# Gated delta rule: triangle inverse in 32-wide blocks, second tile solved without the first tile's state

## Chip, cores and metric

One Trainium2 chip, 8 cores. Each core computes one of the 8 batch elements (256 tokens of 128 features) with the same program and exchanges nothing with the others. The metric is the device time in microseconds of the slowest core, median of several runs.

## What is computed

A decoder of two layers with a post-norm after each part. Layer 0: linear attention with 64 heads of 64, cross attention with 16 heads, 8 experts (top 2). Layer 1: the gated delta rule below, a linear cross attention on prefix sums, 8 gated experts (top 2) and a shared one. The change lies in the delta rule of layer 1 and in the order around it:

```python
def step(S, inp):
    qt, kt, vt, bt, gt = inp
    S = S * jnp.exp(gt)[..., None, None]
    u = bt[..., None] * (vt - jnp.einsum('bhk,bhkv->bhv', kt, S))
    S = S + jnp.einsum('bhk,bhv->bhkv', kt, u)
    ot = jnp.einsum('bhk,bhkv->bhv', qt, S)
    return (S, ot)
```

Four heads, keys of 24 and values of 48 features, 256 steps; everything is float32.

## The kernel before

The 256 tokens are two tiles of 128 rows, one token to a partition. The recurrence is solved tile by tile: within a tile the vectors `u` are the solution of a unit triangular system whose matrix holds products of keys, weighted by decays.

The program is made of strands: `F` (attention of layer 0 with its projections), `X` and `P` (keys and values of the two cross attentions, `P` with the prefix sums and, in step `ratio`, their reciprocal), `C0`, `C1` (layer 0 from the cross attention on), `D` (projections and gates of the delta rule), `S0`, `S1` (delta rule of each tile) and `T0`, `T1` (the rest of layer 1, called the tail here, with the expert layer as its end). Each strand has a generator per engine, cut into steps. `ORDER` says how many steps of which strand come next, and every engine's queue is filled in that one order. Queues are in order, so a step that waits holds up all that stands behind it on its engine. Semaphores tie the engines together; the loads of ScalarE's function tables are written out by `table`, which loads only where the set changes.

In `S`: step `gm` exponentiates the decays (`d_E`, 128 x 512) and masks them, `decay` transposes keys and queries, `kk` multiplies keys by keys and queries (`kk` products, L995) into `d_L` (the two 64-wide diagonal blocks), `d_La` (the block below) and `d_A` (for the output). The inverse of each 64-wide block is built over 6 levels (`LEVELS`): GpSimd masks one level out of `d_L` into `d_Bm` (L1260), TensorE multiplies it with the inverse so far (L1009), ScalarE copies to `d_P` (L1106), TensorE multiplies from both sides (L1020, L1021), VectorE subtracts from `d_X` (L1199). Blocks sit at partitions 0 to 63 and 64 to 127, so two products run side by side in the array. Steps `u`, `u2`, `u3` solve the first half, carry it over with `d_La`, and solve the second half (L1029, L1037); `o` gives the output. Tile 0's state `d_st` then enters tile 1 in step `state` of `S0`: two products with keys and queries (L1056, L1057), scaled by the decay from the tile's start; one part is subtracted from tile 1's right-hand side `d_r` (L1233) before tile 1's solve, the other added to its output.

A tail begins with a square on ScalarE (L1349), goes through the gated norm, the output projection, a norm, the linear cross attention and a norm, and then 10 experts (8 and a shared one in two parts): two pairs of products (L1320), a bias on ScalarE, bias and product on VectorE, `Silu` on ScalarE, the product back (L1338). Hidden values of tile 0 stay in two PSUM banks of its own; tile 1's alternate between its own and tile 0's, so that tile 1's second expert waits for tile 0's last.

## Time and profile before

| | us |
|---|---|
| median of 3 runs | 267.95 (267.75 to 269.39) |
| the profiled execution, its own time | 268.72 |
| its span on the slowest core, core 4 | 267.2 |
| spans of the eight cores | 262.0 to 267.2 |

The profile is of one execution on core 4. Matmuls (PE) and weight loads (PEld) are TensorE's, DVE is VectorE, ACT ScalarE, POOL GpSimd. Starts are in us from the first instruction. Many tiles are regions of three large SBUF tensors, so rows name `wqkv_sb`, `v_sb`, `q_sb` or `o_sb`; of the PSUM, tile 0 has `back` and tile 1 `front` in the delta rule and after it. A float32 matmul leaves two records. The granted clock is a share of 2.4 GHz; the lower level, 1.2 GHz, reads 0.50.

### The profile page before, as it was taken

Reading aid. Unit: us, or ns where it says so; the run is one execution under the profiler, and the core shown is the slowest. Engines: PE = TensorE matmul, PEld = TensorE weight load, DVE = VectorE, ACT = ScalarE, POOL = GpSimd, SP = SyncE. Lnnn points to the kernel's source line nnn. Section 1 sums busy time; section 2 is a strip of 40 time slices with the busy share of each in tenths; the row PEclk is TensorE's granted clock in tenths of the full one; section 3 lists DMA queues with packets and bytes.
Section 4 is the critical chain, followed back from the end, with each engine's and each line's share of the span. In section 5 each row is a group of like instructions: output and inputs, shape, how many; then the busy total and the mean of one; then the engine's idle time right before and its main releaser. Section 6 shows DMA issues by size and latency. Waiting matters only on the chain.

```text
span 267.2 us, 7724 instructions; the slowest of 8 cores (262.0 to 267.2 us)
## 1 busy us (share of the span) xinstructions
PE 204.2 (76%) x3004; PEld 176.4 (66%) x3004; DVE 132.7 (50%) x362; ACT 83.7 (31%) x202; POOL 33.1 (12%) x45
## 2 busy tenths in 40 slices
PE   2998998934778895877999349598968579775991
PEld 1887998824667773765897235387856468675990
DVE  3683333240426446342465477863563455555473
ACT  1001222311210000426654055722120146846550
POOL 0000010020323001000000112453120200010000
PEclk9999999995999998699999675989995559979798
DMA  6999999992000000000068100000000000000000
GB/s 153 306 305 261 337 189 247 279 204 59 2 5 2 5 2 0 4 4 2 0 216 301 75 0 0 4 1 6 2 0 2 0 1 2 0 1 1 2 0 22
DMA packets 4995, 20.08 MB, mean 75 GB/s; under 512 B 480, under 2 KB 1376, under 8 KB 4576
## 3 DMA queue, kind: packets, MB, share of 16 engines
q1 hardware_dynamic: 4816, 19.45, 26.1%
q8 instruction: 25, 0.41, 0.7%
q10 hardware_dynamic: 144, 0.13, 0.1%
q14 instruction: 10, 0.08, 0.1%
HBM read 19.45 MB, written 0.13 MB: 73 GB/s over the span
## 4 chain that ended last, share of the span: by engine, by line
PE 56%; DVE 18%; issue 13%; ACT 6%; POOL 2%; DMA 1%; DVEq 1%; POOLq 0%; ACTq 0%
PE front L387 11%; PE front L378 6%; PE back L1320 5%; PE front L418 4%; PE front L404 2%; DVE nmax L829 2%; ACT L327 2%; PE back L1009 2%; PE back L732 1%; PE back L750 1%; DMA x_inT<-in_xT 1%; PE front L1338 1%; DVE q_sb L1464 1%; DVE res L944 1%; PE back L1338 1%
## 5 line engine op out<-in xcount | busy, mean ns | idle before, releaser
L387 PE MATMUL front<-x_inT,wqkv_sb 128*64 128x128 f32 x512 | 29.4, 274 | 1.9 <-DVE ksum L482 1.0
L387 PEld LDWEIGHTS front<-x_inT,wqkv_sb 128*64 128x64 f32 x512 | 28.0, 137 | 3.6 <-issue 3.1
L1320 PE MATMUL back<-xT,v_sb 128*128 128x128 f32 x120 | 21.0, 324 | 1.9 <-DVE q_sb L1464 1.1
L437 ACT ACTIVATE v_sb<-front 128x1024 f32<-128x1024 f32 x8 | 8.4, 1051 | 41.2 <-PE front L387 41.2
L544 POOL TENSOR_TENSOR mv<-mv,mhalf 128x1 f32<-128x1 f32 x12 | 6.6, 548 | 114.0 <-DVE mv L540 114.0
L1320 PEld LDWEIGHTS back<-xT,v_sb 128*128 128x128 f32 x120 | 18.5, 230 | 3.1 <-issue 2.5
L404 PE MATMUL front<-v_sb,q_sb 64*64 64x66 f32 x512 | 11.5, 240 | 11.3 <-issue 8.1
L378 PE MATMUL front<-x_inT,wqkv_sb 128*128 128x256 f32 x64 | 15.9, 415 | 5.2 <-DMA x_inT<-in_xT 5.2
L487 DVE SCALAR_TENSOR_TENSOR q_sb<-front,ksum 128x1024 f32<-128x1024 f32 x8 | 9.8, 1224 | 20.2 <-PE front L387 20.2
L404 PEld LDWEIGHTS front<-v_sb,q_sb 64*64 64x64 f32 x512 | 10.5, 153 | 12.5 <-issue 12.5
L378 PEld LDWEIGHTS front<-x_inT,wqkv_sb 128*128 128x128 f32 x64 | 13.4, 212 | 7.3 <-issue 5.2
L327 ACT ACT_TABLE_LOAD x10 | 12.8, 1283 | 1.7 <-PEq L1676 1.5
L1464 DVE SCALAR_TENSOR_TENSOR q_sb<-back,small_sb,q_sb 128x128 f32<-128x128 f32 x30 | 9.1, 345 | 7.1 <-PE back L1320 4.3
L1384 ACT ACTIVATE q_sb<-back,small_sb 128x128 f32<-128x128 f32 x30 | 9.4, 363 | 9.6 <-PE back L1320 9.6
L477 DVE SCALAR_TENSOR_TENSOR f_h<-front,f_h 128x512 f32<-128x512 f32 x15 | 10.4, 692 | 3.9 <-PE front L378 3.7
L1338 PE MATMUL front<-v_sb,q_sb 128*128 128x128 f32 x40 | 6.9, 299 | 4.2 <-ACT q_sb L1401 4.2
L418 PE MATMUL front<-wqkv_sb,o_sb 64*64 64x128 f32 x256 | 8.8, 271 | 1.3 <-issue 0.7
L1260 POOL TENSOR_TENSOR wqkv_sb<-wqkv_sb,small_sb 128x256 f32<-128x256 f32 x12 | 8.6, 731 | 9.2 <-PE front L1009 4.2
L445 ACT ACTIVATE f_h<-front 128x660 f32<-128x660 f32 (+1 forms) x4 | 3.1, 776 | 18.7 <-PE front L404 18.7
L1338 PEld LDWEIGHTS front<-v_sb,q_sb 128*128 128x128 f32 x40 | 5.7, 205 | 4.9 <-issue 4.7
L418 PEld LDWEIGHTS front<-wqkv_sb,o_sb 64*64 64x64 f32 x256 | 7.3, 133 | 2.0 <-issue 1.9
L1401 ACT ACTIVATE q_sb<-q_sb 128x256 f32<-128x256 f32 x20 | 8.1, 412 | 1.5 <-DVE q_sb L1464 1.5
(353 smaller groups left out, 419.7 us busy)
## 6 DMA issues: line engine op xcount, KB each, us to landing
wqkv_sb<-in_w_qkv SPq DMA_DIRECT2D x4, 1024.0 KB, 15.6
wqkv_sb<-in_w_o SPq DMA_DIRECT2D x8, 512.0 KB, 11.2
v_sb<-in_g_w SPq DMA_DIRECT2D x1, 3840.0 KB, 15.6
wqkv_sb<-in_w_qkv SPq DMA_DIRECT2D x8, 256.0 KB, 6.6
wqkv_sb<-in_f_w SPq DMA_DIRECT2D x1, 2048.0 KB, 21.3
small_sb<-in_small SPq DMA_DIRECT2D x1, 1519.0 KB, 27.6
small_sb<-in_small SPq DMA_DIRECT2D x1, 836.0 KB, 22.9
x_inT<-in_xT ACTq DMA_DIRECT2D x1, 128.0 KB, 3.9
```

The costliest lines, as they stand in the source:

```text
L327: nc.scalar.preload_act_table_set(name)
L378: mm = nc.tensor.matmul(fb[m % 4][:, k * S:(k + 1) * S], wqkv_sb[:, 0, (2 * m + k) * P:(2 * m + k + 1) * P], x_inT[:, :], start=True, stop ...
L387: mm = nc.tensor.matmul(double[half * HALF:(half + 1) * HALF, i // 4, (i % 4) * P:(i % 4 + 1) * P], wqkv_sb[:, w, (8 * m + i) * HA:(8 * m ...
L404: mm = nc.tensor.matmul(double[ch * HALF:(ch + 1) * HALF, h, k * VW:(k + 1) * VW], q_sb[rows, u, :], v_sb[rows, u, :], start=True, stop=True)
L418: mm = nc.tensor.matmul(double[jh * HALF:(jh + 1) * HALF, ch, 0:D], outs[t][rows, jh * (HA // 2) + j, :], wo_sb[rows, jh * (HA // 2) + j, ...
L477: ins = nc.vector.scalar_tensor_tensor(acc, bank[:, :], 0.0, acc, ALU.max, ALU.add)
L487: ins = nc.vector.scalar_tensor_tensor(q_sb[:, :, 8 * m:8 * m + 8], double[:, :, :].rearrange("p b (i u) -> p u (b i)", u=P), 0.0, ksum[:, ...
L1260: nc.gpsimd.tensor_tensor(d_Bm[:, t, l % 2], d_L[:, t], c("levels")[:, half(l)].unsqueeze(1).to_broadcast([P, HD, HALF]), ALU.mult).then_i ...
L1320: mm = nc.tensor.matmul(hidden_bank(t, e, w)[:, tile(kf)], g_sb[:, w, a:a + P], xT[:, tile(t)], start=True, stop=True)
L1338: mm = nc.tensor.matmul(bank[2 + place[0]][:, tile(place[1])], hs[:, t, j % 2, kf, :], g_sb[:, 2, a:a + P], start=(kf == 0 and j <= E), st ...
L1384: ins = nc.scalar.activation(h1s[:, t, e % 2, kf, :], hidden_bank(t, e, 0)[:, tile(kf)], ACT.Identity, bias=b1[:, n:n + 1])
L1464: ins = nc.vector.scalar_tensor_tensor(h1s[:, t, e % 2, kf, :], hidden_bank(t, e, 1)[:, tile(kf)], b3[:, n:n + 1], h1s[:, t, e % 2, kf, :] ...
```

## The change

- Levels 0 to 4 of the inverse work on four 32-wide diagonal blocks at partitions 0, 32, 64 and 96 (`d_X`, `d_Bm`, `d_P` halve in width, the products double in number); level 5 joins two of them to a 64-wide one, `d_XT`.
- The products for the narrow blocks and their decays (`d_E32`) are computed apart. `d_E`'s mask, `d_La` and `d_A` are multiplied on GpSimd between the level masks, after plain copies out of PSUM on ScalarE. The gates' `Silu` with its two table loads moves from step `kk` of tile 1 to its level 2.
- Tile 1's system is solved for 48 + 24 columns a head: its own values, and its decayed keys. The state then enters by one product with corrected queries (steps `mix` and `state` of `S1`), added to the output.
- In the second expert layer each tile keeps its own two banks.
- `ORDER` is new as a whole: both tiles' levels, tails and experts alternate, `P:ratio` comes after the gates, some steps of the front change places.
- The constants shrink by 190 columns.

```diff
@@ -143,7 +143,7 @@
...
     "D": ["proj", "gates"],
-    "S": ["gm", "decay", "kk"] + ["level", "level2"] * LEVELS + ["u", "u2", "u3", "o", "state"],
@@ -152,11 +152,12 @@
...
 ORDER = """
-    F:38 X:1 F:7 X:1 F:13 C0:1 F:1 C0:1 F:1 C0:1 F:3 C0:1 C1:2 C0:2 C1:1 C0:1 C1:1 C0:1 C1:2 C0:2 C1:1 C0:1 C1:1
-    C0:4 C1:1 C0:2 C1:1 C0:1 C1:3 C0:3 C1:1 C0:2 C1:1 C0:1 C1:2 C0:1 C1:5 C0:1 C1:4 C0:1 C1:1 D:1 P:4 D:1 S0:1 S1:1
-    S0:1 S1:1 S0:3 S1:1 S0:3 S1:2 S0:1 S1:1 S0:2 S1:1 S0:3 S1:1 S0:1 S1:1 S0:1 S1:1 S0:2 S1:1 S0:2 S1:1 T0:2 S1:2
-    T0:2 S1:1 T0:2 S1:1 T0:1 S1:1 T0:1 S1:1 T0:4 S1:1 T1:1 T0:1 T1:1 T0:2 T1:2 T0:1 T1:1 T0:1 T1:1 T0:2 T1:1 T0:1
-    T1:1 T0:1 T1:2 T0:1 T1:1 S1:1 T1:1 T0:2 T1:4 T0:1 T1:1 T0:1 T1:2 T0:1 T1:8 T0:1 T1:1 T0:1 T1:1
+    F:38 X:1 F:1 X:1 F:18 C0:1 F:2 C0:1 F:1 C0:1 F:2 C0:1 C1:1 F:1 C0:1 C1:1 C0:1 C1:1 C0:1 C1:1 C0:1 C1:2 C0:2
+    C1:1 C0:2 C1:1 C0:4 C1:1 C0:1 C1:1 C0:1 C1:3 C0:2 C1:1 C0:1 C1:1 C0:2 C1:2 C0:1 C1:1 C0:1 C1:3 C0:1 C1:2 C0:1
+    C1:4 D:1 P:3 D:1 S0:2 S1:2 P:1 S0:1 S1:1 S0:3 S1:1 S0:1 S1:2 S0:1 S1:1 S0:1 S1:1 S0:2 S1:1 S0:1 S1:1 S0:1 S1:1
+    S0:1 S1:2 S0:1 S1:1 S0:1 S1:1 S0:1 S1:1 S0:1 S1:2 S0:1 S1:1 T0:3 S1:2 T0:2 T1:2 T0:1 T1:2 T0:2 T1:1 T0:1 T1:1
+    T0:1 T1:1 S0:1 T0:2 T1:2 T0:1 T1:1 T0:1 T1:1 T0:1 T1:1 T0:1 T1:1 S0:1 T0:1 T1:3 T0:1 T1:1 T0:1 T1:1 T0:1 T1:1
+    T0:1 T1:1 T0:1 T1:1 T0:1 T1:1 T0:1 T1:1 T0:1 T1:1 T0:2 T1:3 T0:1 T1:2 T0:1
 """
@@ -966,96 +971,135 @@
...
+        def s_banks(t):
+
+            return banks[t][(2, 3)[t]], banks[t][(3, 2)[t]]
+
...
             if t:
                 pe.wait_ge(sem["pkv_copied"], 1)
+                pe.wait_ge(sem["conv_done"], 2)
+            else:
+                pe.wait_ge(sem["wd_ready"], 1)
             pe.wait_ge(tsem["prep_dve"][t], 1)
+            if t:
+                nc.tensor.matmul(narrow[:, 2 * P:2 * P + HD], c("upper"), d_sm[:, 5, t, 0:HD], start=True, stop=True)
+            for pair in range(2):
+                for g in groups:
+                    mm = nc.tensor.matmul(narrow[quarter(g), tile(pair)], c("strict")[:, quarter(g)], d_G[:, t, :, quarter(g ^ pair)],
+                                          start=True, stop=True)
+            mm.then_inc(tsem["prep_psum"][t], 1)
...
             pe.wait_ge(sem["kqb_ready"], t + 1)
-            if t:
-                nc.tensor.matmul(bank[1][:, 3 * P:3 * P + HD], c("upper"), d_sm[:, 5, t, 0:HD], start=True, stop=True)
...
-            pe.wait_ge(tsem["prep_act"][t], 2)
-            if t == 0:
-                pe.wait_ge(sem["wd_ready"], 1)
+            if t:
+                pe.wait_ge(sem["gate_silu"], 1)
+                pe.wait_ge(sem["cum_exp"], 1)
+            else:
                 pe.wait_ge(sem["kqb_ready"], NT)
-            else:
-                pe.wait_ge(sem["cum_exp"], 1)
-                pe.wait_ge(sem["conv_done"], 2)
-                pe.wait_ge(sem["gate_silu"], 1)
+            pe.wait_ge(tsem["prep_act"][t], 3)
+            for pair in range(2):
+                for g in groups:
+                    for h in range(HD):
+                        at = 2 * P + pair * QUARTER
+                        nc.tensor.matmul(bank[h][quarter(g), at:at + QUARTER], d_kqT[quarter(h), t, 0, quarter(g)],
+                                         d_kqT[quarter(h), t, 2, quarter(g ^ pair)], start=True, stop=True)
             for h in range(HD):
-                rows = slice(h * DKP, (h + 1) * DKP)
-                nc.tensor.matmul(bank[h][:, 0:2 * P], d_kqT[rows, t, 0, :], d_kqT[rows, t, 1:3, :], start=True,
+                nc.tensor.matmul(bank[h][half(0), 2 * P + HALF:3 * P], d_kqT[quarter(h), t, 0, half(0)], d_kqT[quarter(h), t, 2, half(1)],
+                                 start=True, stop=True)
+            for h in range(HD):
+                nc.tensor.matmul(bank[h][:, tile(3)], d_kqT[quarter(h), t, 0, :], d_kqT[quarter(h), t, 1, :], start=True,
                                  stop=True).then_inc(tsem["kk_psum"][t], 1)
...
-                pe.wait_ge(tsem["bm_ready"][t], l + 1)
+                if l < LEVELS - 1:
+                    pe.wait_ge(tsem["bm_ready"][t], l + 1)
                 if l == 0:
-                    pe.wait_ge(tsem["ma_ready"][t], 2)
-                for g in range(2):
+                    pe.wait_ge(tsem["prep_act"][t], 5)
...
                     for h in range(HD // 2):
-                        for b in range(2):
-                            rhs = d_X[half(b), t, g, 0, h, :] if l else c("ident")[half(b), half(b)]
-                            mm = nc.tensor.matmul(bank[3 * g][half(b), half(h)], d_Bm[half(b), t, l % 2, 2 * g + h, :], rhs,
-                                                  start=True, stop=True)
+                        for g in groups if l < LEVELS - 1 else (0, 2):
+                            if l == 0:
+                                mm = nc.tensor.matmul(place[quarter(g), quarter(h)], d_Bm[quarter(g), t, 0, 2 * pair + h, :],
+                                                      ident[quarter(g), quarter(g)], start=True, stop=True)
+                            elif l < LEVELS - 1:
+                                mm = nc.tensor.matmul(place[quarter(g), quarter(h)], d_Bm[quarter(g), t, l % 2, 2 * pair + h, :],
+                                                      d_X[quarter(g), t, pair, 0, h, :], start=True, stop=True)
+                            else:
+                                mm = nc.tensor.matmul(place[quarter(g + 1), quarter(h)], d_L[quarter(g), t, 1, 2 * pair + h, :],
+                                                      d_X[quarter(g), t, pair, 0, h, :], start=True, stop=True)
...
                                 if l < LEVELS - 1:
-                                    nc.tensor.matmul(bank[1 + g][half(b), half(h)], xT_block, p_block, start=True, stop=True)
-                                mm = nc.tensor.matmul(bank[1 + g][half(b), half(2 + h)], p_block, xT_block, start=True, stop=True)
+                                    nc.tensor.matmul(place[quarter(g), quarter(h)], xT_block, p_block, start=True, stop=True)
+                                    mm = nc.tensor.matmul(place[quarter(g), quarter(2 + h)], p_block, xT_block, start=True, stop=True)
+                                else:
+                                    nc.tensor.matmul(place[quarter(g - 1), quarter(h)], p_block, xT_block, start=True, stop=True)
+                                    mm = nc.tensor.matmul(place[quarter(g), quarter(h)], ident[quarter(g), quarter(g)], xT_block, start=True,
+                                                          stop=True)
@@ -1083,31 +1127,48 @@
...
+            spare, narrow = s_banks(t)
             table(EXP_SET)
             act.wait_ge(tsem["prep_psum"][t], 1)
+            nc.scalar.activation(d_E32[:, t].rearrange("p a h t -> p (a h t)"), narrow[:, 0:2 * P], ACT.Exp).then_inc(tsem["prep_act"][t], 1)
+            if t:
+                nc.scalar.activation(d_sm[:, 6, 0, 0:HD], narrow[:, 2 * P:2 * P + HD], ACT.Exp).then_inc(sem["cum_exp"], 1)
+            act.wait_ge(tsem["prep_psum"][t], 2)
             nc.scalar.activation(d_E[:, t].rearrange("p h t -> p (h t)"), bank[0][:, :], ACT.Exp).then_inc(tsem["prep_act"][t], 1)
...
             yield "decay"
-            if t:
-                table(SILU_SET)
+            gates = d_gs.rearrange("p t h v -> p (t h v)")
+            four = (back, front)[t]
+            if t == 0:
                 act.wait_ge(sem["g_psum"], 1)
-                nc.scalar.activation(d_gs.rearrange("p t h v -> p (t h v)"), fb[3][:, 0:NT * VD], ACT.Silu).then_inc(sem["gate_silu"], 1)
-                table(EXP_SET)
+                nc.scalar.activation(gates, fb[3][:, 0:NT * VD], ACT.Copy).then_inc(sem["gate_silu"], 1)
+            act.wait_ge(tsem["kk_psum"][t], HD)
+            act.wait_ge(tsem["ma_ready"][t], 1)
+            nc.scalar.activation(d_La[half(0), t], four[half(0), :, 2 * P + HALF:3 * P], ACT.Copy).then_inc(tsem["prep_act"][t], 1)
+            nc.scalar.activation(d_A[:, t], four[:, :, tile(3)], ACT.Copy).then_inc(tsem["prep_act"][t], 1)
             yield "kk"
             for l in range(LEVELS):
+                if t and l == 2:
+                    table(SILU_SET)
+                    act.wait_ge(sem["gate_silu"], 1)
+                    nc.scalar.activation(gates, gates, ACT.Silu).then_inc(sem["gate_silu"], 1)
+                    table(EXP_SET)
@@ -1166,71 +1227,75 @@
...
-            dve.wait_ge(tsem["prep_dve"][t], 2)
+            four = (back, front)[t]
...
-            four = (back, front)[t]
-            for b in range(2):
-                ins = nc.vector.tensor_tensor(d_L[half(b), t], four[half(b), :, P + b * HALF:P + (b + 1) * HALF], d_E[half(b), t, :, half(b)],
-                                              ALU.mult)
-            ins.then_inc(tsem["ma_ready"][t], 1)
-            nc.vector.tensor_tensor(d_La[half(0), t], four[half(0), :, P + HALF:2 * P], d_E[half(0), t, :, half(1)], ALU.mult)
-            nc.vector.tensor_tensor(d_A[:, t], four[:, :, 0:P], d_E[:, t], ALU.mult).then_inc(tsem["ma_ready"][t], 1)
+            nc.vector.tensor_tensor(d_L[:, t], four[:, :, 2 * P:2 * P + HALF].rearrange("p h (a t) -> p a h t", a=2), d_E32[:, t],
+                                    ALU.mult).then_inc(tsem["ma_ready"][t], 1)
             yield "kk"
...
+                if l == LEVELS - 1:
+                    for pair in range(2):
+                        dve.wait_ge(tsem["x_updated"][t], 2 * (l - 1) + pair + 1)
+                        ins = nc.vector.tensor_scalar(d_XT[:, t, 2 * pair:2 * pair + 2, quarter(0)], d_X[:, t, pair, 1], c("sides")[:, 1:2], None,
+                                                      ALU.mult)
+                    chain(ins)
...
+                        if l < LEVELS - 1:
+                            xs = d_X[:, t, pair].rearrange("p a h t -> p (a h t)")
+                            nc.vector.tensor_tensor(xs, xs, bank[1 - pair][:, 0:P], ALU.subtract).then_inc(tsem["x_updated"][t], 1)
+                        else:
+                            nc.vector.tensor_scalar(d_XT[:, t, 2 * pair:2 * pair + 2, quarter(1)],
+                                                    bank[1 - pair][:, half(0)].rearrange("p (h t) -> p h t", h=HD // 2), c("sides")[:, 0:1], None,
+                                                    ALU.mult).then_inc(tsem["x_updated"][t], 1)
...
             if t:
+                both = by_head(bank[1][:, 0:wide])
+                dve.wait_ge(sem["kd_ready"], 2)
                 dve.wait_ge(tsem["o_psum"][t], 1)
-                nc.vector.tensor_tensor(of, bank[1][:, 0:VD], d_t[:, 1].rearrange("p h v -> p (h v)"), ALU.add).then_inc(tsem["tail_dve"][t], 1)
+                nc.vector.tensor_tensor(kqb[:, 1, 1, :, 0:DK], kqb[:, 1, 1, :, 0:DK], both[:, :, DV:], ALU.subtract).then_inc(sem["kd_ready"], 1)
+                chain(nc.vector.tensor_copy(d_o[:, t], both[:, :, 0:DV]))
...
-            if t == 0:
+            yield "mix"
+            if t:
                 dve.wait_ge(sem["ks_psum"], 1)
-                dve.wait_ge(sem["cum_exp"], 1)
-                for a in range(2):
-                    ins = nc.vector.tensor_tensor(d_t[:, a], bank[2][:, a * VD:(a + 1) * VD].rearrange("p (h v) -> p h v", v=DV),
-                                                  d_sm[:, 6, 0, 0:HD].unsqueeze(2).to_broadcast([P, HD, DV]), ALU.mult)
-                chain(ins)
-                nc.vector.tensor_tensor(d_r[:, 1], d_r[:, 1], d_t[:, 0], ALU.subtract).then_inc(sem["r_ready"], 1)
+                nc.vector.tensor_tensor(d_o[:, t], d_o[:, t], by_head(bank[3][:, 0:VD]), ALU.add).then_inc(tsem["tail_dve"][t], 1)
@@ -1239,34 +1304,51 @@
...
-            if t == 0:
-                gps.wait_ge(tsem["prep_dve"][0], 2)
-                gps.wait_ge(sem["kqb_ready"], 1)
-                nc.gpsimd.tensor_tensor(d_kh, kqb[:, t, 0], d_E[:, t, :, P - 1].unsqueeze(2).to_broadcast([P, HD, DKP]),
-                                        ALU.mult).then_inc(sem["kh_ready"], 1)
+            if t:
+                cum = d_sm[:, 6, 0, 0:HD].unsqueeze(2).to_broadcast([P, HD, DK])
+                gps.wait_ge(sem["kqb_ready"], NT)
+                gps.wait_ge(tsem["prep_psum"][1], 3)
+                gps.wait_ge(sem["cum_exp"], 1)
+                nc.gpsimd.tensor_tensor(d_r[1][:, :, DV:], kqb[:, 1, 2, :, 0:DK], cum, ALU.mult).then_inc(sem["kd_ready"], 1)
+                nc.gpsimd.tensor_tensor(kqb[:, 1, 1, :, 0:DK], kqb[:, 1, 1, :, 0:DK], cum, ALU.mult).then_inc(sem["kd_ready"], 1)
             yield "decay"
-            if t:
-                gps.wait_ge(sem["gate_silu"], 1)
-                nc.gpsimd.tensor_tensor(d_gs.rearrange("p t h v -> p (t h) v"), d_gs.rearrange("p t h v -> p (t h) v"),
-                                        c("d_gn").unsqueeze(1).to_broadcast([P, NT * HD, DV]), ALU.mult).then_inc(sem["gate_scaled"], 1)
             yield "kk"
...
-                                        ALU.mult).then_inc(tsem["bm_ready"][t], 1)
...
                 yield "level"
+                if l == 0 and t == 0:
+                    gps.wait_ge(tsem["prep_act"][t], 2)
+                    nc.gpsimd.tensor_tensor(d_kh, kqb[:, t, 0], d_E[:, t, :, P - 1].unsqueeze(2).to_broadcast([P, HD, DKP]),
+                                            ALU.mult).then_inc(sem["kh_ready"], 1)
+                elif l == 1:
+                    gps.wait_ge(tsem["prep_act"][t], 4)
+                    nc.gpsimd.tensor_tensor(d_La[half(0), t], d_La[half(0), t], d_E[half(0), t, :, half(1)], ALU.mult).then_inc(tsem["ma_ready"][t], 1)
+                elif l == 2:
+                    gps.wait_ge(tsem["ma_ready"][t], 2)
+                    nc.gpsimd.tensor_tensor(d_E[:, t], d_E[:, t], up, ALU.mult).then_inc(tsem["prep_dve"][t], 1)
+                elif l == 3:
+                    gps.wait_ge(tsem["prep_act"][t], 5)
+                    gps.wait_ge(tsem["prep_dve"][t], 2)
+                    nc.gpsimd.tensor_tensor(d_A[:, t], d_A[:, t], d_E[:, t], ALU.mult).then_inc(tsem["ma_ready"][t], 1)
+                elif l == LEVELS - 1 and t:
+                    gps.wait_ge(sem["gate_silu"], 2)
+                    nc.gpsimd.tensor_tensor(d_gs.rearrange("p t h v -> p (t h) v"), d_gs.rearrange("p t h v -> p (t h) v"),
+                                            c("d_gn").unsqueeze(1).to_broadcast([P, NT * HD, DV]), ALU.mult).then_inc(sem["gate_scaled"], 1)
                 yield "level2"
-            yield from ("u", "u2", "u3", "o", "state")
...
         def hidden_bank(t, e, w):
 
-            return banks[t * (1 - e % 2)][w]
+            return banks[t][w]
@@ -1309,12 +1392,8 @@
...
                         read = tsem[("h1_ready", "prod_ready")[w]]
-                        if t == 0 and e:
-                            pe.wait_ge(read[0], e)
-                        elif e == 1:
-                            pe.wait_ge(read[0], E + NSH)
-                        elif e:
-                            pe.wait_ge(read[1], e - 1)
+                        if e:
+                            pe.wait_ge(read[t], e)
```

## Rows read from the trace of the kernel before

**Rows 1.** page, busy times, then shares of the chain that ended last

```profile
PE 204.2 (76%) x3004; PEld 176.4 (66%) x3004; DVE 132.7 (50%) x362; ACT 83.7 (31%) x202; POOL 33.1 (12%) x45
...
PE 56%; DVE 18%; issue 13%; ACT 6%; POOL 2%; DMA 1%; DVEq 1%; POOLq 0%; ACTq 0%
```

**Rows 2.** windows: us; PE, PEld, DVE, ACT, POOL busy (x); PEclk, DMA share, GB/s

```profile
0.00:151.40 151.40, 118.09 (x2127) 103.53 (x2127) 66.44 (x147) 36.56 (x74) 14.31 (x18) 0.95 0.47 131
151.40:168.00 16.60, 12.63 (x31) 7.69 (x31) 12.11 (x30) 8.05 (x19) 2.62 (x3) 0.66 0.00 0
203.30:213.10 9.80, 5.83 (x30) 4.75 (x30) 4.40 (x15) 1.23 (x4) 1.27 (x3) 0.50 0.00 0
213.10:262.50 49.40, 39.70 (x263) 36.36 (x263) 26.99 (x109) 27.64 (x76) 3.25 (x6) 0.85 0.01 1
```

**Rows 3.** timeline of TensorE, delta rule: start us, us, engine line

```profile
172.09 0.68 PE L1009 MATMUL back<-small_sb,wqkv_sb 64*64 64x64 f32 x16 [2.27 <-DVE wqkv_sb L1181]
...
185.22 0.45 PE L1009 MATMUL back<-wqkv_sb 64*64 64x64 f32 x8
...
198.44 0.68 PE L1009 MATMUL front<-wqkv_sb 64*64 64x64 f32 x16 [2.02 <-POOL wqkv_sb L1260]
...
201.83 1.08 PE L1029 MATMUL front<-wqkv_sb 64*64 64x48 f32 x8
```

**Rows 4.** timeline of ScalarE and VectorE, table load to tails

```profile
169.85 1.28 ACT L327 ACT_TABLE_LOAD   x1
...
193.66 0.36 DVE L1224 COPY wqkv_sb<-back 128x192 f32<-128x192 f32 x1 [0.47 <-PE back L1049]
...
195.24 0.36 ACT L1349 ACTIVATE wqkv_sb<-wqkv_sb 128x192 f32<-128x192 f32 x1
195.25 0.36 DVE L1233 TENSOR_TENSOR wqkv_sb<-wqkv_sb,o_sb 128x192 f32<-128x192 f32 x1
...
211.68 0.36 ACT L1349 ACTIVATE wqkv_sb<-wqkv_sb 128x192 f32<-128x192 f32 x1 [3.67 <-DVE wqkv_sb L1219]
```

**Rows 5.** timeline of TensorE, second expert layer

```profile
213.48 2.05 PE L1320 MATMUL back<-xT,v_sb 128*128 128x128 f32 x8
...
220.92 1.16 PE L1320 MATMUL back<-xT,v_sb 128*128 128x128 f32 x8
...
240.36 1.14 PE L1320 MATMUL front<-xT,v_sb 128*128 128x128 f32 x8
...
246.87 0.68 PE L1338 MATMUL front<-v_sb,q_sb 128*128 128x128 f32 x4 [3.13 <-ACT q_sb L1401]
...
261.64 0.68 PE L1338 MATMUL front<-v_sb,q_sb 128*128 128x128 f32 x4 [0.83 <-ACT q_sb L1401]
```

**Rows 6.** timeline of VectorE and TensorE ahead of the delta rule

```profile
102.28 0.35 DVE L548 TENSOR_SCALAR res<-res,mv 128x128 f32<-128x128 f32 x1 [0.80 <-POOL mv L544]
...
159.75 0.99 PE L958 MATMUL front<-small_sb,wqkv_sb 128*128 128x8 f32 x4 [3.41 <-ACT wqkv_sb L1066]
...
160.88 0.63 DVE L632 TENSOR_TENSOR_SCAN p_ratio<-one,qpad 128x256 f32<-128x256 f32 x1
```

**Rows 7.** windows of TensorE alone: level products; then L404 alone

```profile
181.00:182.50 1.50, 1.50 (x58) 1.00 0.06 16
...
54.90:56.50 1.60, 1.57 (x96) 1.00 1.00 210
```

**Rows 8.** groups by line and form, 168 to 213 us: updates of `d_X`

```profile
L1199 DVE TENSOR_TENSOR wqkv_sb<-wqkv_sb,back 128x256 f32<-128x256 f32 x8 | 3.3, 419 | 4.1 <-PE back L1021 3.9
```

**Rows 9.** timeline of GpSimd, delta rule

```profile
171.78 0.87 POOL L1250 TENSOR_TENSOR wqkv_sb<-wqkv_sb,small_sb 128x384 f32<-128x384 f32 x1
...
178.11 0.73 POOL L1260 TENSOR_TENSOR wqkv_sb<-wqkv_sb,small_sb 128x256 f32<-128x256 f32 x1 [0.93 <-PE back L1009]
```

**Rows 10.** windows of TensorE for L1320 alone, tile 0, then tile 1

```profile
220.90:235.80 14.90, 9.29 (x56) 0.95 0.01 1
252.20:259.60 7.40, 5.34 (x40) 1.00 0.00 0
```

158 lines of the change are left out of this document (89 added, 69 removed).

## Prediction

> **What bounds the kernel now.** I read the page first. TensorE is busy 76% of the span and VectorE 50%; the chain that ended last lies on TensorE for 56% and in bare issue for 13% [rows 1]. So the bound is TensorE where it is fed, and the way from engine to engine where it isn't. To see which is where I cut the span into stages [rows 2]. Up to 151.4 us TensorE is busy 118.1 of 151.4 us at a granted clock of 0.95. The gates (151.4 to 168) and the stretch from 203.3 to 213.1 stand at 0.66 and 0.50, the latter being the lower level of 1.2 GHz. The experts, 213.1 to 262.5, hold 39.7 us of busy TensorE in 49.4 us.
>
> Then the timelines of the delta rule and the tails, for where each tile is. Tile 0's first inverse level starts at 172.09 and its last at 185.22; tile 1's last level starts at 198.44, after 2.02 us of waiting for GpSimd, and its solve at 201.83 [rows 3]. Tile 0's tail begins at 195.24, tile 1's at 211.68 [rows 4]. Tile 0's experts start at 213.48, tile 1's at 240.36 [rows 5]. So tile 1 trails by 16 us at the tail and by 27 at the experts, and runs most of its experts alone. The time hangs on that. Tile 0's state is not what holds tile 1: the correction of tile 1's `d_r` (L1233) runs at 195.25 [rows 4], 6 us ahead of tile 1's solve. The written order does it, which puts tile 0's tail and experts between tile 1's steps on in-order queues.
>
> **The change, part by part.** Sums go against the profiled span of 267.2 us. Its own run took 268.72, so 1.5 us lie around the span, and it stood 0.8 us over the median of 267.95.
>
> *Order ahead of the delta rule.* VectorE starts its second pair of `nmax` reductions behind a normalization that began at 102.28 [rows 6], though the scores had long been there; now the reductions come first. That takes one normalization with its wait, about 0.7 us, off a chain of reduction, shift and scores. `P:ratio` goes behind the gates: its scan held VectorE until 160.88 + 0.63 = 161.5, while the gate products it then reads were done by 160.7 [rows 6]; 0.6 us. Together −1.3 us. The other moves in the front (`X:values`, cross-attention steps among each other) lie under full TensorE [rows 2] and cost nothing; without that cover each would cost its own 0.3 to 1 us. The parameters shrink by 190 columns, in a transfer that nothing waits for: nothing.
>
> *Preparation of the delta rule.* Off VectorE: the masks of `d_E` and three of four products. Onto TensorE: 8 narrow mask products, and 40 instead of 4 products for `kk` (one matmul is two records). Moved: `P:ratio` stands between the gates and the first `d_L`, a reciprocal and a scan of 0.63 us, and in GpSimd's queue two operations ahead of tile 0's first level mask, for which TensorE then waits. Its cost is what is left when `kk` is done: between 0 (the longer `kk` covers it) and 3 us (reciprocal, scan and two masks-worth of 0.73 us in full). Nearer the first, since `kk` itself now takes some 1.5 us; I take +1.0. ScalarE now copies `d_La` and `d_A` out of PSUM, and level 0 waits for both copies, as it waits today for VectorE's two products of the same sizes: nothing more. Tile 0's first level: 172.1 − 1.3 + 1.0 = 171.8.
>
> *32-wide levels.* Per tile and level the matmuls double, 24 to 48, so 48 to 96 records. No product of 32 rows and 32 columns is in the trace. Pairs of 64-wide tiles ran 58 records in 1.50 us, 26 ns each; four 64-wide tiles side by side, with 66 columns, 96 records in 1.60 us, 17 ns each [rows 7]. Now it is four tiles with half the columns. Bounds: 8 ns (the second row, halved with the columns) and 26 ns (the first, as if nothing were won). Nearest is the second row; I take 12 ns, so 96 records are 1.2 us against 48 × 26 = 1.25: TensorE gains nothing. The copies and updates of half the width do: an update takes 0.42 us now [rows 8], perhaps 0.3 after. Tile 0's levels come every (185.22 − 172.09) / 5 = 2.6 us [rows 3]. I save 0.2 each, −0.8 us over four, and with both tiles in step take a pace of 2.5 us.
>
> *GpSimd.* It takes over the masks of `d_E`, `d_A` and `d_La` of both tiles, queued between the level masks. 256 elements take 0.73 us, 384 take 0.87 [rows 9]: 0.5 us for a new level mask of 128, about 1.2 us for 512 (bounds 1.0 along that slope, 1.5 as twice 256). Ahead of tile 1's last level mask lie 9 × 0.5 + 0.6 + 2 × 0.6 + 4 × 1.2 = 11.1 us, from about 172 to 183, and the pace wants it at 181: 2 us.
>
> *A new wait on ScalarE.* The two table loads around the gates' `Silu`, 1.28 us each [rows 4], lay ahead of the first level, under other work. They move into tile 1's level 2, where tile 1's copies of `d_P` stand behind 3 us of them, and behind those tile 0's copies of level 3, and TensorE's second products. GpSimd catches up meanwhile, so this isn't a sum: both together 2.2 us, bounds 0 and 5.
>
> So tile 0 goes from first level to output in (193.66 + 0.36 − 172.09 [rows 4]) = 21.9 − 0.8 + 2.2 = 23.3 us, and its tail begins at 195.1, as today. Tile 1's follows 2 to 3 us later: its solve is wider (72 columns a head, not 48) and then comes one transpose, copy, product and addition. 211.7 becomes about 198: this is the gain.
>
> *Tails.* From tail to experts tile 0 takes 18.2 us (195.24 to 213.48), nearly one dependent chain; tile 1's steps fit in its gaps: 213.3.
>
> *Experts.* A tile's first two carry two table loads and the gating chain: 213.48 to 220.92 is 7.4 us for tile 0, 240.36 to 246.87 is 6.5 us for tile 1 [rows 5]. The new order puts tile 1's pair behind tile 0's third expert, and ScalarE takes them in turn: 213.3 + 7.4 + 6.5 = 227.2. Then 7 experts of tile 0 and 8 of tile 1 alternate. When TensorE was fed, 40 records, five experts, took 7.40 us, 1.48 each [rows 10]: 15 × 1.48 = 22.2, to 249.4. Trailing products, three of 0.45 us, 250.8. From TensorE's end (261.64 + 0.68 [rows 5]) to the span's are 4.9 us: 255.7.
>
> Run 257.2, median 0.8 less: **256 us**, 12 under 267.95.
>
> **The rivals.**
> *A record has a floor* (the slower side). If a 32-wide record costs 29 ns, a little over today's pair, the four levels' 768 records outgrow the 2.5 us pace, which covers 13 ns each: 768 × 16 = 12.3 us; the 288 others (`kk`, first and last level, taken at 15) 288 × 14 = 4.0. 256 + 16.3 = 272 us. At about 25 ns it eats the whole gain; that is where it decides. For it: nothing 32-wide is in the trace. Against it: 17 ns with four tiles [rows 7]. 0.07.
> The Trainium skill (TensorE: Matmul & The Clock Gate, the question on 56 ns) has start to start never under about 25 ns, however few the columns; an estimate by that figure is 256 + 768 × 12 ns + 288 × 10 ns = 268 us, no gain. The 17 ns of rows 7 speak against it where neighbours stand on different tiles of the array.
>
> *Experts keep a single tile's pace.* Each tile gets single banks, as tile 0 has today: seven experts in 14.90 us with two table loads, (14.9 − 2.6) / 7 = 1.76 us [rows 10]. If alternating doesn't fill that, 15 × 0.28 = 4 us more and, with stalls between tiles, up to 2.13 each and 10 more: 260 to 266. Against: between two turns of a tile lies the other's turn. 0.14.
>
> *GpSimd and ScalarE both in full*: 5 us instead of 2.2, and the preparation at 3: 261 us. 0.15.
>
> *The order gains nothing*: tile 1's tail steps, in in-order queues with tile 0's, delay each other step for step: 267 us. Against: from 203.3 to 213.1 TensorE, busiest of all, works 5.83 of 9.80 us [rows 2]. 0.05.
>
> *Better than charged*: tile 1's gating pair is hidden under tile 0's experts, GpSimd keeps up: 251 us. 0.17.
>
> **How the numbers follow.** The forecast has 0.42. 249 to 264 takes it in with the 251, the 261 and most of the experts' case, 0.86 in all. A difference of 1% (2.7 us) is about what can be told from none. Faster by more: 0.86; within: 0.07 (the order, 0.02 of the experts' case); slower: 0.07.
>
> **What would show it.** The starts of both tails by ScalarE's square (195 and 198); the first expert products (213, about 220); their pace after that (1.48 us); records of level products per us (83 at 12 ns); waits of level products for GpSimd and ScalarE (2 us in all); a granted clock near 0.50 in the tails. The forecast is wrong if both solves end after 200, or if TensorE idles over a tenth of the last 25 us.

## The result: 283 us, slower, and where the time went

| | before | after |
|---|---|---|
| median beside each other, us | 268.67 (267.75 to 269.55, 4 runs) | 282.93 (278.54 to 285.86, 4 runs) |
| ratio, 95% interval | | 1.0389 (1.033 to 1.0448) |
| spans of the eight cores, us | 262.0 to 267.2 | 271.8 to 284.0 |

In two of after's four executions, the profiled one among them, cores 4 and 5 or 4 to 7 had a lower granted clock than the others (0.74 to 0.75, beside some 0.82), so the ratio goes by the two without it, 278.54 and 280.34, and what follows, but for the page of core 4, reads core 0, against core 0 or 4 of before. The page still answers [rows 1]: TensorE's records, its share of the chain, and one row of the table of DMA queues that I had not looked at, before and after.

```profile
PE 225.9 (80%) x3627; PEld 196.1 (69%) x3627; DVE 125.0 (44%) x357; ACT 85.3 (30%) x210; POOL 35.6 (13%) x51
...
q8 instruction: 29, 0.48, 0.7%
...
PE 70%; issue 11%; DVE 10%; ACT 4%; POOL 2%; DMA 1%; DVEq 1%; POOLq 0%; ACTq 0%
```

```profile
q8 instruction: 25, 0.41, 0.7%
```

The windows by stage of after (core 0; columns as in [rows 2]): front, preparation, levels with the solve, tails, experts.

```profile
0.00:148.00 148.00, 118.68 (x2127) 104.83 (x2127) 64.22 (x147) 36.31 (x74) 14.32 (x18) 0.94 0.46 133
148.00:169.00 21.00, 17.34 (x233) 11.36 (x235) 12.39 (x32) 11.26 (x27) 3.98 (x8) 0.68 0.01 2
169.00:206.00 37.00, 25.92 (x990) 23.77 (x991) 13.67 (x41) 8.35 (x26) 11.06 (x17) 0.54 0.02 4
206.00:233.00 27.00, 16.74 (x56) 12.12 (x55) 11.49 (x49) 6.95 (x19) 4.67 (x7) 0.50 0.00 0
233.00:271.80 38.80, 31.31 (x230) 29.36 (x229) 23.13 (x90) 22.45 (x65) 1.56 (x3) 0.90 0.02 5
```

And the timeline's marks, on TensorE (first level, solve, experts of either tile, last product) and on ScalarE (both tails' squares), answering [rows 3 to 5]:

```profile
168.96 0.45 PE L1037 MATMUL back<-small_sb,wqkv_sb 32*32 32x32 f32 x32 [0.16 <-ACT wqkv_sb L1151]
...
195.58 1.05 PE L1069 MATMUL back<-wqkv_sb 64*64 64x48 f32 x8
...
227.88 5.30 PE L1399 MATMUL back<-xT,v_sb 128*128 128x128 f32 x20
...
237.11 4.18 PE L1399 MATMUL front<-xT,v_sb 128*128 128x128 f32 x16
...
266.02 0.68 PE L1417 MATMUL front<-v_sb,q_sb 128*128 128x128 f32 x4 [0.27 <-ACT q_sb L1480]
```

```profile
205.95 0.36 ACT L1428 ACTIVATE wqkv_sb<-wqkv_sb 128x192 f32<-128x192 f32 x1 [10.02 <-DVE wqkv_sb L1293]
...
211.96 0.35 ACT L1428 ACTIVATE wqkv_sb<-wqkv_sb 128x192 f32<-128x192 f32 x1
```

Front and preparation came out as forecast or a little better. Then tile 0 takes 37.0 us from its first level to its tail, not 23.3; tile 1's tail starts at 212.0, not 198. Both tails and the experts take about what was forecast. So the loss is in the levels, where TensorE is busy for only 25.9 of 37.0 us, at a clock of 0.54. Before had 0.93 in the same stage of core 0 (173.3 to 196.8).

The same marks were read on all eight cores of every run. This table has the medians over the cores, in us:

| run | ratio to before (95%) | projections to first level | first level to tail 0 | to tail 1 | tail 1 to end |
|---|---|---|---|---|---|
| before | 1 | 20.7 | 23.6 | 40.1 | 54.3 |
| forecast for after | 0.955 | | 23.3 | 26.2 | 57.7 |
| after | 1.0389 (1.033 to 1.0448) | 21.0 | 37.4 | 43.5 | 60.1 |
| after_again | 1.0229 (1.0139 to 1.032) | 21.0 | 37.4 | 43.4 | 60.2 |
| order_alone | 1.0255 (1.0165 to 1.0346) | 24.0 | 25.3 | 38.9 | 60.5 |
| old_order | 1.0496 (1.0432 to 1.056) | 22.6 | 33.1 | 53.0 | 54.4 |
| fill_levels | 1.0819 (1.0749 to 1.0888) | 21.5 | 50.3 | 57.1 | 60.4 |
| fill_all | 1.0741 (1.0621 to 1.0861) | 21.5 | 49.0 | 55.9 | 59.3 |
| one_record | 0.9962 (0.99 to 1.0023) | 21.5 | 27.9 | 33.9 | 60.5 |
| split64 | 1.1329 (1.1182 to 1.1477) | 20.8 | 56.2 | 75.8 | 55.5 |
| front_only | 1.0029 (0.9971 to 1.0087) | 21.7 | 23.9 | 40.2 | 54.8 |
| shift | 1.0724 (1.0662 to 1.0786) | 29.0 | 40.6 | 46.6 | 59.9 |
| one_record_old | 1.02 (1.0161 to 1.024) | 22.5 | 24.5 | 44.2 | 54.7 |
| one_record_64 | 0.9952 (0.9909 to 0.9996) | 20.9 | 23.0 | 39.4 | 54.7 |
| fill_tails | 0.9996 (0.9957 to 1.0035) | 21.8 | 28.0 | 34.0 | 60.7 |
| narrow8 | 1.0275 (1.0159 to 1.0392) | 21.1 | 37.1 | 43.1 | 60.3 |
| silu_early | none, few comparable runs | 22.7 | 28.1 | 34.1 | 60.3 |
| masks_dve | none, few comparable runs | 22.9 | 26.0 | 32.0 | 60.4 |
| one_record_64_new | 1.017 (1.0074 to 1.0266) | 23.8 | 21.8 | 35.4 | 60.5 |
| masks_only | 0.9893 (0.9857 to 0.993) | 21.5 | 26.1 | 32.1 | 59.8 |
| masks_kk | 0.9892 (0.9837 to 0.9948) | 21.5 | 25.8 | 31.8 | 60.4 |

Each ratio is against the kernel before on the same chip; on the chips of the experiments that one took 276 to 278 us. front_only, which has before's delta rule, shows where most of the 8 us more lie there: its projections start at 156.6 us (median of the cores), not at 150.4, and its stages behind them are those of before to 1.0 us.

### The profile page after: what moved, and what is told of

Its sections match the earlier page's. It is cut to its first block, busy times and chain, and to the rows that moved or that the text cites. A ratio compares the mean times of both kernels' runs of the same rounds, so it can differ in the third digit from the quotient of the medians.

```text
span 284.0 us, 9001 instructions; the slowest of 8 cores (271.8 to 284.0 us)
## 1 busy us (share of the span) xinstructions
PE 225.9 (80%) x3627; PEld 196.1 (69%) x3627; DVE 125.0 (44%) x357; ACT 85.3 (30%) x210; POOL 35.6 (13%) x51
## 4 chain that ended last, share of the span: by engine, by line
PE 70%; issue 11%; DVE 10%; ACT 4%; POOL 2%; DMA 1%; DVEq 1%; POOLq 0%; ACTq 0%
PE front L392 12%; PE front L383 6%; PE front L423 6%; PE front L1399 4%; PE back L1399 3%; PE front L409 3%; PE back L1417 2%; PE back L755 2%; PE back L737 2%; PE front L737 2%; DMA x_inT<-in_xT 1%; PE front L755 1%; DVE nmax L834 1%; PE front L1417 1%; PE front L708 1%
## 5 line engine op out<-in xcount | busy, mean ns | idle before, releaser
L392 PE MATMUL front<-x_inT,wqkv_sb 128*64 128x128 f32 x512 | 34.1, 306 | 1.0 <-DVE ksum L487 1.0
L392 PEld LDWEIGHTS front<-x_inT,wqkv_sb 128*64 128x64 f32 x512 | 33.5, 157 | 1.8 <-issue 1.8
L1399 PE MATMUL back<-xT,v_sb 128*128 128x128 f32 x80 | 13.7, 321 | 1.7 <-DVE q_sb L1543 1.7
L1399 PEld LDWEIGHTS back<-xT,v_sb 128*128 128x128 f32 x80 | 12.3, 230 | 2.5 <-issue 2.5
L1399 PE MATMUL front<-xT,v_sb 128*128 128x128 f32 x80 | 13.1, 311 | 0.2
L1399 PEld LDWEIGHTS front<-xT,v_sb 128*128 128x128 f32 x80 | 11.6, 219 | 0.8 <-issue 0.8
L423 PE MATMUL front<-wqkv_sb,q_sb 64*64 64x128 f32 x256 | 9.5, 305 | 0.3 <-issue 0.3
L423 PEld LDWEIGHTS front<-wqkv_sb,q_sb 64*64 64x64 f32 x256 | 8.4, 152 | 1.2 <-issue 0.9
L1543 DVE SCALAR_TENSOR_TENSOR q_sb<-back,small_sb,q_sb 128x128 f32<-128x128 f32 x20 | 6.1, 344 | 5.5 <-ACT q_sb L1463 4.0
L532 POOL TENSOR_TENSOR o_sb<-f_h,rnorm 128x640 f32<-128x640 f32 (+1 forms) x2 | 4.2, 2112 | 31.8 <-DVE rnorm L500 31.8
```

The costliest lines, as they stand in the source:

```text
L392: mm = nc.tensor.matmul(double[half * HALF:(half + 1) * HALF, i // 4, (i % 4) * P:(i % 4 + 1) * P], wqkv_sb[:, w, (8 * m + i) * HA:(8 * m ...
L423: mm = nc.tensor.matmul(double[jh * HALF:(jh + 1) * HALF, ch, 0:D], outs[t][rows, jh * (HA // 2) + j, :], wo_sb[rows, jh * (HA // 2) + j, ...
L1399: mm = nc.tensor.matmul(hidden_bank(t, e, w)[:, tile(kf)], g_sb[:, w, a:a + P], xT[:, tile(t)], start=True, stop=True)
```

## First experiments: the clock, the order, the moved work

Three theories. 1: the 32-wide products let TensorE's clock fall (0.50 from 172 to 233 us), and all of that stretch runs at 1.2 GHz. 2: the order, with both tails side by side, is what costs. 3: the masks moved to GpSimd and the `Silu` moved on ScalarE hold the levels.

**order_alone**: the kernel before, with the change's `ORDER` less `mix`, `S0:state` ahead of tile 1's solve, and

```diff
-            return banks[t * (1 - e % 2)][w]
+            return banks[t][w]
```

> The kernel before with the new order alone: 64-wide levels, tile 1 still solved with tile 0's state, single banks for each tile's experts, both tails side by side. Theory 1 (the 32-wide products let the granted clock fall, and the whole stretch behind them runs at 1.2 GHz): here the levels are 64-wide, the clock stays at 1.00 through them, tile 0's tail starts by 196 us, tile 1's by 202, and the run takes 255 to 263 us. Theory 2 (the two tails side by side leave no dense work on TensorE, and that is what costs): the clock is 0.50 from about 200 to 228 here too, tile 0's experts start no earlier than 218, and the run takes 266 to 275 us. Theory 3 (the masks moved to GpSimd and the Silu moved on ScalarE hold the levels): as theory 1, since neither is moved here.

1.0255. The order loses by itself, with the clock at 1.00 through most of the levels (183 to 200 us on core 0), where theory 1 had wanted a gain. Tile 1's tail starts 1.2 us sooner after the first level, but that level is 3.3 us later, and from tile 1's tail to the end it takes 60.5 us, not 54.3.

**old_order**: the changed kernel with the reverse edit and before's order.

> The changed kernel with the order of before (and its banks for tile 1's experts): 32-wide levels, GpSimd's masks and the moved Silu stay. Tile 0's tail and experts again lie between tile 1's steps. Theory 1 (32-wide products let the clock fall): the granted clock is 0.50 from about 172 us until tile 0's experts start, and the run is over 275 us. Theory 2 (the tails side by side): the clock comes back as before, and the run takes 265 to 272 us. Theory 3 (GpSimd, ScalarE): tile 1's last level is late by 3 to 6 us against before whatever the clock, 272 to 276 us.

1.0496, worse still: 33.1 and 53.0 us for the levels and solves. So 32-wide levels, with the masks and the `Silu` where the change has them, are slow in either order; the new order adds to tile 0's part (37.4) and takes from tile 1's (43.5). The clock stood at 0.50 from 183 to 244 us on core 0, as theory 1 had it, and the run was as slow as it had said.

**fill_levels**, **fill_all**: products that nobody reads, ahead of waits.

```diff
+        def filler(place, count):
+            for _ in range(count):
+                nc.tensor.matmul(place, c("d_wtop"), c("d_wbot"), start=True, stop=True)
...
+                    filler(bank[1][:, tile(3)], 2)
                     for pair in range(2):
```

> The changed kernel with two products of 128 x 128 by 128 columns, whose results nobody reads, ahead of each level step and each of the solve's last four steps of both tiles, where TensorE waits anyway. Theory 1: the granted clock stays at 1.00 from 172 to about 206 us, tile 1's tail starts at 207 instead of 212, and the run takes 276 to 279 us; the rest of the loss, in the tails, stays. Theories 2 and 3: the levels don't gain by a faster TensorE (other engines pace them): tile 1's tail at 211 to 213, and the run takes 282 to 285 us, the fillers' own time included.

> As the former, and two such products behind every step of both tails. Theory 1: the granted clock stays at 1.00 to the experts, tile 0's experts start at 220 instead of 228 us and the run takes 266 to 272 us. Theory 3: the clock rises but the levels and tails are paced by the way from engine to engine: 278 to 283 us. If the fillers (28 for each tile in the tails, some 0.1 to 0.2 us each) are in the way themselves, the run comes out over 285.

Both lost 7 to 8%. On core 3 of fill_all the clock did what it was meant to. Windows of that core, the levels and then the tails, and the same two for the fillers alone (TensorE's busy time and records, then the clock):

```profile
176.00:218.00 42.00, 36.88 (x1104) 31.55 (x1105) 13.92 (x41) 8.30 (x27) 11.18 (x17) 0.99 0.01 4
218.00:244.60 26.60, 20.92 (x162) 18.72 (x161) 12.74 (x55) 8.22 (x21) 4.63 (x7) 1.00 0.00 1
```

```profile
176.00:218.00 42.00, 20.00 (x112) 0.99 0.01 4
218.00:244.60 26.60, 14.15 (x104) 1.00 0.00 1
```

Tile 0's tail started 41 us after its first level, but the fillers ran for 20.0 of these 42 us. So neither run says what the levels would take at the higher clock without fillers. They do show its price for a record. A group of 32 records of 32-wide products, on core 0 of after at 0.50 and on core 3 of fill_all at 1.00:

```profile
179.08 0.71 PE L1040 MATMUL back<-wqkv_sb 32*32 32x32 f32 x32
```

```profile
195.34 0.45 PE L1046 MATMUL front<-wqkv_sb 32*32 32x32 f32 x32
```

One record lasts 0.24 us in the first and 0.19 in the second (means of their lines), so the starts lie 15 and 8 ns apart. Over all such groups and cores it is 15 ns at 0.50 and 10 ns in fill_all at 1.00. Tiles 0 and 1 have 928 of these records in their levels: by an estimate from these numbers, the clock costs 928 × 5 ns = 4.6 us of TensorE's time there. Theory 1 was neither shown nor out, and so I went back to the trace of after and asked what TensorE waits for in the levels. The timeline has five pauses whose releaser is "issue":

```profile
178.09 0.36 PE L1055 MATMUL back<-wqkv_sb 32*32 32x32 f32 x8 [1.54 <-issue]
...
181.69 0.26 PE L1055 MATMUL back<-wqkv_sb 32*32 32x32 f32 x2 [1.02 <-issue]
...
183.18 0.58 PE L1040 MATMUL back<-wqkv_sb 32*32 32x32 f32 x25
185.57 0.33 PE L1040 MATMUL back<-wqkv_sb 32*32 32x32 f32 x7 [1.82 <-issue]
...
189.69 0.21 PE L1056 MATMUL front<-wqkv_sb 32*32 32x32 f32 x1 [1.99 <-issue]
...
193.93 0.21 PE L1056 MATMUL front<-wqkv_sb 32*32 32x32 f32 x1 [1.51 <-issue]
```

They sum to 7.9 us. The third one parts a group of 32 records at the 25th, where the program has no wait. And the transfers of the same stretch, 168 to 208 us (slices of 1 us; a 16 is one piece of 16 KB), then those of before in 40 us of its own levels:

```profile
GB/s 16 0 8 0 16 0 0 16 0 0 0 16 0 0 0 25 0 0 0 16 0 0 0 16 0 0 0 16 0 0 0 0 0 0 16 0 0 0 0 0
...
q8 instruction: 9, 0.15, 1.5%
```

```profile
q8 instruction: 5, 0.08, 0.9%
```

The eighth, 12th, 16th, 20th and 24th slice have one each; by the trace these transfers start at 175.9, 179.4, 183.1, 187.0 and 191.1 us. Each pause begins 0.6 to 1.3 us behind such a start and ends 2.2 to 2.8 us behind it. The other cores of after have the same: five or six pauses of over 0.6 us each, 7.1 to 9.8 us in all, with a piece every 3.4 to 4.4 us. In the levels of before the pieces come 4.7 to 8.5 us apart, and no core has a pause by issue over 0.8 us. By the page, 2 × 3627 records in 29 pieces are 250 a piece. A 32-wide level has 48 matmuls with two loads and two products each, 192 instructions, 384 for both tiles: one and a half pieces a level. This is theory 4: **TensorE is held by the supply of its own instructions**. The trace of before had held a sign of it, in its front, at the very products of [rows 7] that I took the pace from (waits of TensorE on core 4, 50 to 95 us):

```profile
PE front L404 <- issue: 8.1, 4, 6.6
```

The longest of these, 6.6 us, ends 2.75 us behind the start of a piece's transfer at 61.3; further on the pieces come every 3.4 to 4.4 us. The Trainium skill (Runtime: NRT & Kernel Launch, on instruction fetch) describes pieces of 16 KB, 256 instructions, that the sequencer fetches over a queue of its own while it executes, at a cost that is mostly hidden. The size agrees with the 250; the pauses of 1.0 to 2.0 us do not agree with "mostly hidden" here.

## Experiments on the supply of instructions

**after_again**: no edit.

> The changed kernel once more, unchanged, as the measure for the runs beside it on the same chip. By the former comparison 1.033 to 1.045 times the kernel before. A new theory is at stake in this set (theory 4): TensorE is held by the supply of its own instructions. Its program comes in pieces of 16 KB over queue q8; in the changed kernel eight pieces come between 168 and 197 us, one every 3.5 to 4.1 us, and TensorE stands still after some of them for 1.3 to 2 us in the middle of a group of products, with nothing to wait for; the kernel before has four in a stretch of 29 us. Expected here by theory 4: the same eight pieces, 3.5 to 4.1 us apart, and pauses by issue of 1 to 2 us.

The same stage times to 0.1 us, and the same pauses: five or six a core, 7.9 to 9.0 us in all.

**one_record**: bfloat16 operands, so one load and one product a matmul.

```diff
+        def upper_half(a):
+            return a.bitcast(BF16)[:, 1::2]
...
-    nc.tensor.matmul(place[quarter(g), quarter(h)], xT_block, p_block, start=True, stop=True)
+    nc.tensor.matmul(place[quarter(g), quarter(h)], upper_half(xT_block), upper_half(p_block), start=True, stop=True)
```

> The changed kernel with the operands of all level products read as bfloat16 (the upper halves of the same float32 numbers), so a product is one weight load and one matmul record instead of two of each: half the instructions in the levels (464 fewer for each tile), the same products, waits, copies and order. The inverse is computed with less precision. Theory 4 (supply): 3.6 pieces of 16 KB fewer, 10 to 14 us less in the levels; tile 0's tail starts 22 to 27 us after its first level instead of 37, and the run is 0.95 to 0.97 times that of the unchanged one, level with the kernel before. Theory 1 (the clock): TensorE does even less, the clock stays at 0.50, the levels take 34 us or more and the run is within 1.5%. Theory 3 (the ways between engines, GpSimd, ScalarE): at most the 0.4 us that a level's second products shrink by, 1 to 3 us in all, 0.99.

27.9 us to tile 0's tail instead of 37.4, and 0.9962 beside 1.0229. The clock is no higher: 0.54 on core 6 from 177 to 204 us. So the levels can be 9.5 us shorter at the low clock. On core 6 three pauses are left, 3.5 us in all (waits of TensorE by line):

```profile
PE back L1060 <- issue: 1.4, 1, 1.4
PE front L1044 <- issue: 1.3, 1, 1.3
...
PE back L1063 <- issue: 0.8, 1, 0.8
```

That fits theory 4, but only some 4 us of the 9.5 are pauses (7.9 less 3.5 to 4.5). Most of the rest is what TensorE no longer executes: 464 records fewer, and those that are left 12 ns apart, not 15. And the columns streamed are halved as well. **narrow8** parts the two: all instructions, a quarter of the columns in levels 1 to 4.

```diff
-    nc.tensor.matmul(place[quarter(g), quarter(h)], xT_block, p_block, start=True, stop=True)
+    nc.tensor.matmul(place[quarter(g), h * QUARTER:h * QUARTER + 8], xT_block, p_block[:, 0:8], start=True, stop=True)
```

> The changed kernel (float32) with every product of levels 1 to 4 cut to 8 of its 32 moving columns: as many instructions, weight loads and waits as before, a quarter of the columns streamed; three quarters of the inverse's products are left out. Theory 4 (supply of instructions): pauses as in the unchanged kernel, five of 1.3 to 2.2 us, tile 0's tail 35 to 37 us behind its first level, and the run is 1.02 to 1.035 times the kernel before. If TensorE's own work in the levels (the columns, at a clock of 0.50) is what makes them long: tile 0's tail 26 to 30 us behind, and the run is 0.99 to 1.00.

37.1 us, 1.0275: as the changed kernel, within the intervals. With a quarter of the columns nothing is won, and the pauses stand at the same lines, 7.8 us in all (core 7; the same view of after has 3.5 + 2.6 + 2.0 = 8.1 us there):

```profile
PE front L1056 <- issue: 3.1, 2, 1.8
PE back L1055 <- issue: 2.9, 2, 1.9
PE back L1040 <- issue: 1.8, 2, 1.6
```

So it is the number of instructions, not what they stream. Their records came 15 ns apart as before. What narrow8 can't part is the supply of instructions from a cost of each instruction on TensorE, at the clock of 0.50 that it had too. **shift** asks whether the pauses belong to places in the program.

```diff
             yield "proj"
+            for _ in range(128):
+                pe.wait_ge(sem["middle_loaded"], 16)
```

> The changed kernel with 128 waits on a semaphore that has long been reached, in TensorE's queue behind the delta rule's projections, where TensorE waits for the convolution anyway: half a piece of 16 KB (256 instructions) more of program ahead of the levels, nothing else. Theory 4 (supply of instructions): every pause of 1.3 to 2.2 us in the levels moves half a piece earlier in the program (to other products), with as many of them or one more or less, each ending 2.2 to 2.8 us behind the start of a transfer on q8; the run stays within 1% of the unchanged kernel (1.02 to 1.035 times the kernel before). If something at a fixed place of the program causes the pauses (an engine, a bank, a table load), they stay at the same products.

1.0724. I had held the waits for free; they put the first level off by 8 us (29.0, not 21.0), the supply of their own half piece included. What they were to show they did show: the pauses moved to other products, and seven of them, 1.4 to 2.1 us each and 12.5 us in all, fell into the levels instead of five with 7.9 us; tile 0's tail came 3.2 us later behind its first level. Three of the seven, timeline of core 2:

```profile
188.87 0.30 PE L1057 MATMUL back<-wqkv_sb 32*32 32x32 f32 x4 [2.07 <-issue]
...
192.77 0.30 PE L1057 MATMUL front<-wqkv_sb 32*32 32x32 f32 x4 [1.78 <-issue]
...
200.60 0.21 PE L1058 MATMUL front<-wqkv_sb 32*32 32x32 f32 x1 [1.70 <-issue]
```

**split64**: the kernel before, each level product cut in two.

```diff
+    for c2 in range(2):
+        cols = slice(c2 * 32, c2 * 32 + 32)
...
+        mm = nc.tensor.matmul(bank[3 * g][half(b), h * HALF + c2 * 32:h * HALF + c2 * 32 + 32],
+                              d_Bm[half(b), t, l % 2, 2 * g + h, :], rhs[:, cols], start=True, stop=True)
```

> The kernel before with each product of its 64-wide levels cut into two of 32 columns: twice the instructions in the levels (96 to 192 for a tile and level, the number of the changed kernel), the same arithmetic, blocks, waits, order. Theory 4: the levels get 3.6 more pieces of 16 KB to wait for; tile 0's tail starts 4 to 10 us later after its first level than in the kernel before (23.5 us there), and the run takes 1.015 to 1.04 times the kernel before. Theories 1 and 3: a record of 32 columns costs about half of one of 64, and the run is within 1%.

1.1329, far more than any theory said, and not by the supply: TensorE has no pause by issue over 0.6 us in its levels on any core, and the pieces come every 6 to 8 us for the most part. Windows of TensorE alone, first ten us of split64's levels, then the kernel before with 64 columns, then the changed kernel's 32 × 32 products, all at a clock of 0.50:

```profile
190.00:200.00 10.00, 10.00 (x179) 0.50 0.01 4
```

```profile
176.00:177.80 1.80, 1.76 (x32) 0.50 0.01 5
```

```profile
175.00:176.20 1.20, 1.20 (x106) 0.50 0.05 14
...
182.30:183.50 1.20, 1.20 (x100) 0.50 0.06 14
```

A record of a pair of 64-wide tiles takes 57 ns at that clock with 32 columns and 55 with 64, start to start: it has a floor. The counts of a window take in records that began ahead of it; with each of the 106 and 100 records 0.24 us long, the starts lie 14 ns apart in the last two. By the same reckoning the 26 ns that [rows 7] gave me for pairs at 1.00 are about 29. The run was of no use for the supply, but it shows the floor of my first rival, at 64 rows and not at 32.

## Experiments on the order, the tails and the moved work

**front_only**: the kernel before with the new order up to the gates.

> The kernel before with the new order up to the gates alone (cross-attention steps, normalization behind the second maximum, the scan's ratio behind the gates), and its own order from there on. In the traces the projections start 3 to 4 us earlier in the changed kernel (148.0 against 151.4 to 152.5 us). If that is the order's doing, the run takes 0.985 to 0.99 times the kernel before; if it is the lighter first transfer or chance, 0.997 to 1.003.

1.0029: no gain. The 1.3 us that I gave to this part aren't there.

**one_record_old** and **one_record_64** (half the instructions, in the order of before; the latter with 64-wide levels), **one_record_64_new** (64-wide, in the new order):

> The 32-wide levels with half the instructions (bfloat16 operands), in the order of before, with its banks. Part of theory 2, now beside theory 4: the order of the change costs 2 to 3% by itself. If so, and if the 32-wide solve without tile 0's state is worth anything, 0.96 to 0.985 times the kernel before; if the order suits this solve and only the supply spoilt it, this is slower than the one in the new order (0.996): 1.01 to 1.03.

> The kernel before, its own 64-wide levels and order, with the operands of the level products read as bfloat16: half the instructions and records there, less precision. In the former profile of before TensorE is busy 24 of 27 us from 173 to 200. If TensorE bounds that stretch in the kernel before: 4 to 8 us less, 0.97 to 0.985. If the ways between engines do: 0 to 2 us less, 0.993 to 1.

> The kernel before with half the instructions in its 64-wide levels (0.995 times the kernel before in its own order), in the new order with own banks, tile 1 still solved with tile 0's state. Theory 2 (the new order costs 2 to 3% by itself, as the 64-wide kernel in float32 showed, 1.026): 1.015 to 1.03. If that loss was TensorE's, which had two tiles' float32 levels in step to do: 0.99 to 1.005.

With light levels the new order still costs the 64-wide kernel 2.2% (1.017 against 0.9952), but the 32-wide one gains 2.4% from it (0.9962 against 1.02). The stages say why. In the new order the way from tile 1's tail to the end takes 59.8 to 60.7 us in every run that has it but fill_all (59.3), in the old one 54.3 to 55.5: 5 to 6 us more, because tile 0's experts no longer lie in tile 1's tail. The 64-wide kernel's first level comes later by 2.9 us too (23.8 against 20.9), the 32-wide one's 1.0 us sooner. The order pays only if tile 1's tail starts that much earlier. Unheld by tile 0's state it does by 6.2 us in one_record (33.9 against 40.1), which is a tie; with the state's chain it does so by 4.0 us only (35.4 against 39.4). Half the instructions are worth 0.5% to the 64-wide kernel, 0.9% at most; the clock fell to 0.50 in its levels too (176 to 227 us on core 2), and whether that took the rest wasn't tried.

**fill_tails**: one_record, with two such fillers (bfloat16) behind every step of the tails.

> The 32-wide kernel in the new order with half the instructions in the levels, plus two products of 128 x 128 by 128 columns (bfloat16, results not read) behind every step of both tails, where TensorE mostly waits. If the granted clock of 0.50 in the tails is what makes them long (22.9 us from tile 1's square to tile 0's first expert): the clock rises, the 22.9 become 18 to 20 us, and the run is 0.98 to 0.99 times the kernel before (0.996 without them). If the tails are chains from engine to engine: 22 to 24 us whatever the clock, and the run stays at 0.99 to 1.00.

0.9996. The clock rose for a few us only, so this doesn't test the clock. What there is on it is fill_all: with the clock up on core 3, 21.6 us from tile 1's square to tile 0's first `Silu` of the experts, beside 22.9. The fillers' 14.15 us of TensorE stand in the same stretch, so the higher clock may be worth more than the 1.3 us, and how much of the tails is a chain from engine to engine stays open.

**silu_early** and **masks_dve**, both on one_record:

```diff
+            if t:
+                table(SILU_SET)
+                act.wait_ge(sem["g_psum"], 1)
+                nc.scalar.activation(gates, fb[3][:, 0:NT * VD], ACT.Silu).then_inc(sem["gate_silu"], 1)
+                table(EXP_SET)
             yield "decay"
...
-                    nc.gpsimd.tensor_tensor(d_E[:, t], d_E[:, t], up, ALU.mult).then_inc(tsem["prep_dve"][t], 1)
+                    nc.vector.tensor_tensor(d_E[:, t], d_E[:, t], up, ALU.mult).then_inc(tsem["prep_dve"][t], 1)
```

> The 32-wide kernel with half the instructions in the levels (0.996 times the kernel before), and the gates' Silu with its two table loads taken out of tile 1's third level and put ahead of the first levels, reading PSUM directly. If the move of the Silu into the levels costs what I charged with GpSimd (1 to 3 us): 0.985 to 0.992. If the loads are hidden behind GpSimd's masks and TensorE's pauses there, or delay the first level as much as they gain: 0.994 to 1.0.

> As the former, and the masks and products of d_La, d_E and d_A given back to VectorE, in the same steps, so that GpSimd has only the level masks. In the trace of the changed kernel VectorE's level-0 operations of 0.21 us take 1.2 and 2.1 us beside GpSimd's 128 x 512 operations. If that costs what it seems to (about 3 us early in the levels): 0.98 to 0.987. If VectorE's 1.5 us more for each tile take it back: as the former.

Too few of their runs were comparable for a ratio, but the stages are clear. The early `Silu` makes the first level 1.2 us later and the levels no shorter (28.1 us): in the levels it costs nothing. Masks on VectorE shorten them by 2 us (26.0). So **masks_only** leaves the `Silu` where the change has it, and **masks_kk** also halves the narrow `kk` products' instructions.

> The 32-wide kernel with half the instructions in the levels (0.996 times the kernel before) and the masks and products of d_La, d_E and d_A on VectorE, the Silu where the change has it. The same with the Silu ahead of the levels had tile 0's tail 26.0 us behind its first level (median of the cores) instead of 27.9 to 28.1, but a first level 1.3 us later. If both effects are what they look like: 0.987 to 0.991 times the kernel before, faster than both kernels. If the Silu's loads then stand in the way of the levels (with the masks gone they have no cover): 0.994 to 1.0.

> As the former, with the operands of the 36 narrow kk products of each tile read as bfloat16 too: 72 records and 72 weight loads fewer for each tile ahead of and beside the first level. By the supply of instructions (0.56 of a 16 KB piece less in all) and TensorE's work there: the first level 0.5 to 1.5 us earlier, 0.983 to 0.99 times the kernel before. If the first level waits for other engines: as the former.

0.9893 (0.9857 to 0.993): 1.1% less than before, at the price of bfloat16 products in the inverse. masks_kk adds nothing, and its output is off by 0.029 of the reference's size. What the masks did can be seen in the views. TensorE waited for level 0's `d_X` in one_record (core 6), which in masks_only (core 0) is 0.9 us for tile 0, about as it was, and nothing for tile 1:

```profile
PE front L1044 <- DVE wqkv_sb L1250: 2.2, 2, 1.2
...
PE back L1044 <- DVE wqkv_sb L1250: 0.8, 2, 0.5
```

```profile
PE back L1044 <- DVE wqkv_sb L1250: 0.9, 2, 0.5
```

And the timelines: VectorE's `d_X` operation (128x64), beside GpSimd's masks in after, and the slowest of its kind in masks_only:

```profile
170.17 2.13 DVE L1244 TENSOR_TENSOR wqkv_sb<-small_sb,wqkv_sb 128x64 f32<-128x64 f32 x1
...
172.36 1.17 DVE L1244 TENSOR_TENSOR wqkv_sb<-small_sb,wqkv_sb 128x64 f32<-128x64 f32 x1
```

```profile
170.00 0.72 POOL L1333 TENSOR_TENSOR wqkv_sb<-wqkv_sb 64x256 f32<-64x256 f32 x1
170.68 0.86 POOL L1324 TENSOR_TENSOR wqkv_sb<-wqkv_sb,small_sb 128x128 f32<-128x128 f32 x2
171.50 0.72 POOL L1333 TENSOR_TENSOR wqkv_sb<-wqkv_sb 64x256 f32<-64x256 f32 x1
172.19 1.25 POOL L1336 TENSOR_TENSOR wqkv_sb<-wqkv_sb,small_sb 128x512 f32<-128x512 f32 x1
```

```profile
175.98 0.21 DVE L1248 TENSOR_TENSOR wqkv_sb<-small_sb,wqkv_sb 128x64 f32<-128x64 f32 x1
...
176.24 0.50 DVE L1248 TENSOR_TENSOR wqkv_sb<-small_sb,wqkv_sb 128x64 f32<-128x64 f32 x1
```

The slowest, 2.13 us, ran beside masks of 64x256 and 128x128, and the 1.17 us beside the one of 128x512. That GpSimd's work beside it is what slowed VectorE is read from these rows; no run moved the masks in time and left them on GpSimd.

## Why the prediction was wrong, point by point

The forecast was 256 us with 0.86 for faster; it came out slower, on the side that had 0.07.

- **Order ahead of the delta rule, −1.3 us**: not found. front_only is 1.0029.
- **Preparation, +1.0**: projections to first level took 21.0 us against 20.7, +0.3 and within its bounds.
- **A 32-wide record at 12 ns**: 10 ns at 1.00 and 15 ns at 0.50, so about right only for a clock between the two. The rival with a floor of 29 ns is out for 32-wide tiles, and the 25 ns that I had weighed from the Trainium skill (TensorE: Matmul & The Clock Gate, the question on 56 ns) don't hold for neighbours on different tiles.
- **"96 records are 1.2 us ... TensorE gains nothing", a level pace of 2.5 us**: this is the step that failed. I counted what the records take on the array, and not that they double the instructions, which have to be brought in. Five pauses of 7.9 us are the direct part. Halving the instructions, their supply and their execution together, took 9.5 us off (37.4 to 27.9), about 4 of them pauses, and narrow8 shows that the columns had no part in it. Of the 14.1 us by which the levels and solve of tile 0 outran 23.3, this is two thirds.
- **The clock in the levels**: a term that the sum put at nothing. I had it at 0.50 in the tails only, and it fell at 171.6 us, at the start of the levels. At 15 ns the 96 records of a level take 1.4 us and those of two tiles 2.9, more than the 2.5 us pace even without a pause. The 4.6 us estimated above overlap with the 9.5, as fewer records also cost less at the low clock; no run had the change's levels at 1.00 without fillers, so the clock's own share stays open.
- **GpSimd and ScalarE, together 2.2 us**: of the right size, by luck, as the mechanism was another. TensorE's waits in the levels name GpSimd nowhere, and the moved `Silu` cost nothing; VectorE was slowed by GpSimd beside it, 1.8 to 2.1 us.
- That leaves 2.8 us (26.1 against 23.3) in masks_only, whose three remaining pauses are 4.3 us. But masks_only has half the records in the levels, and no 32-wide run in the new order was free of pauses. So whether the 23.3 would have held for the float32 change without them is not shown.
- **Tile 1's tail 2 to 3 us behind tile 0's**: 6.0 us. Tile 1's transpose, copy, product and addition alone stand behind both solves.
- **Tails and experts, 57.7 us from tile 1's tail to the end**: 60.1. The clock, forecast at 0.50 in the tails, stays there to 233, through tile 0's first experts (L1399, 227.88), and what part of the 2.4 us that is was not tested. The pace of the experts held: their alternation ends with TensorE fed.
- **That the order is the gain**: it is a cost of 5 to 6 us at the end, which the forecast did carry (57.7 against 54.3, in part), and it is paid back only by a tile 1 that is early. The rival "the order gains nothing" had the price of that nearly right, 267 us, and the wrong reason.

Sum by the stages' medians: −1.2 us to the first level (170.6 against 171.8), +17.3 to tile 1's tail, +2.4 behind it: 18.5, against 274.0 − 255.7 = 18.3.

## What to carry to other kernels

Count instructions, not only records and columns: a change that cuts matmuls into smaller tiles multiplies loads and products. An estimate from the paces above: at a record every 15 ns and a load with each, a dense group of 32-wide products uses up a piece of 250 instructions in 1.9 us, less than the 2.2 to 2.8 us from the start of a transfer to the end of a pause; pairs of 64-wide tiles take 3.6 us at 29 ns. The traces bear this out: pauses by issue of 1 us and more stand in the levels of every 32-wide kernel in the new order, and of none of the 64-wide ones. How far apart the pieces come on average doesn't decide: one_record paused behind pieces 3.6 to 6.8 us apart, order_alone with pieces 4.0 us apart and more did not. The table of DMA queues (pieces of kind "instruction") and waits put down to issue show it; a lower-precision operand, one load and one product a matmul, is then worth more than its arithmetic. Read the granted clock of the stage that is changed, too, before a pace is carried over from a row at another clock. And work laid side by side pays only for what it brings forward: read what had been lying in the gap that it closes.

## What the runs showed of the hardware

- Instruction pieces of 16 KB came one in 3.4 to 4.4 us in the levels of after, and with a quarter of the columns (narrow8) at much the same distance; a pause on core 0 lasts until 2.2 to 2.8 us behind the start of the transfer. That the transfer is what TensorE waits for is read from this coincidence, from narrow8 and from shift; no run changed the fetching itself.
- Records of 32-wide float32 products, four tiles side by side, came 15 ns apart at a granted clock of 0.50 and 10 ns apart at 1.00 (after, fill_all); with 8 columns, not 32, it was 15 ns at 0.50 all the same (narrow8). Pairs of 64-wide tiles: 29 and 55 ns.
- The granted clock stood at 0.50 for 61 us of after, and in split64 with TensorE busy 10.00 of 10.00 us: records of small tiles in close order did not bring it up, in these runs.
- A satisfied wait in TensorE's queue isn't free: 128 of them took some 8 us, 0.06 us each with what their supply cost.
- A 128x64 operation of VectorE on SBUF, 0.21 us at its shortest, took up to 2.13 us beside GpSimd's.
